# A DLRM tower on one core: U on 32x64 tiles of TensorE, layers 1 and 2 on 128x32 tiles, the late hot chunk on quads 3, 5 and 7, and one early one-hot matrix on ScalarE

## The chip, the core and the metric

The kernel runs on one core of a Trainium2 chip. The metric is the device time of one launch in microseconds (us), lower is better. Engines as they are named here: TensorE (PE; its weight loads are listed apart as PEld), VectorE (DVE), ScalarE (ACT), GpSimd (POOL) and SyncE (SP), which only issues transfers.

## What is computed

For 2048 rows of a batch, 40 embedding rows of 32 numbers are looked up (tables of 1000 to 125000 rows). For each of the 780 pairs of fields i < j a bilinear form is taken with its own 32x32 matrix. The 780 values and 16 dense ones go through a three-layer MLP. All in float32:

```python
e = stack([tbl_f[ids[:, f]] for f in range(40)], axis=1)      # 2048 x 40 x 32
z = einsum('bke,kef,bkf->bk', e[:, I], W, e[:, J])            # 2048 x 780
h = concatenate([z, dense_ctx], axis=1)                       # 2048 x 796
h = maximum(h @ W_top1 + b_top1, 0)                           # 512
h = maximum(h @ W_top2 + b_top2, 0)                           # 256
y = h @ W_top3                                                # 2048 x 1
```

## The kernel before

The batch is cut into 4 groups of 512 rows (the moving side of every matmul). The 40 fields are 10 chunks of 4 fields; a chunk is a tile e_t of 128 partitions (4 fields x 32) by 512. A pair of chunks is a quad: 50 quads per group, 200 in all, of which 20 are diagonal (a chunk with itself).

For one quad: `multiply` (lines 954 to 988) makes U, the moving chunk's fields times the matrices of their pairs. For each of the 4 fields r it takes the 32 partitions of e_t and a 32x128 weight tile into a PSUM bank of its own (line 986); the four run beside each other in the four row groups of the array. A diagonal quad does the same with 16 tiles of 32x32 (line 980). A float32 matmul is two instructions, each with its weight load. VectorE then multiplies U with the partner chunk in two products (line 853), and `add` (line 990) sums each product over 32 partitions by a matmul with ones on 128x32 tiles into z_ps (line 998). After 8 quads a z tile is full and ScalarE copies it to z_t.

Where e_t comes from: small tables (hot chunks: 4 in group 0, then 3, 3 and 2) are looked up by a matmul with one-hot matrices, one for each slice of 125 table rows. A step ("hot", h, kk) is slice kk of hot chunk h; h 0 to 3 are group 0's. The one-hot matrix is built by VectorE in one instruction (line 805) or by ScalarE in two (lines 720 and 723); there are 6 slots for them. Which slices ScalarE builds is listed in `ACT_EARLY`, `ACT_THEN` and a range (lines 170 to 177). `BUILD_QUADS` and `ACT_BUILDS` (lines 344 to 353) say behind which quad each one is built. The hot tables are split into bfloat16 parts by `first_parts` (ScalarE) and `last_parts` (VectorE); chunk 3's (the `LATE_CHUNK`) are split within the loop, at quads 2 and 3. The other chunks are gathered by GpSimd, 16 indirect transfers for a chunk (line 639), in the fixed order of `GATHER_LIST`, with 5 buffers; VectorE transposes each into e_t (`turn_rows`, line 816) once its rows have landed.

The order is written out by hand. `SIDE[n]` holds the steps placed on quad n (`place`, `place_pairs`, lines 262 to 269): hot slices, layer-1 and layer-2 steps of the group before, "early" layer-1 steps of the group itself, transposes ("turn"). All engines walk the same lists. TensorE's loop takes for each odd n: U of n, the steps of SIDE[n], U of n+1, the sums of n-1 and n, the steps of SIDE[n+1]. U of quad n waits for the first product of n-1. VectorE takes for each n: two products, transposes of SIDE[n], builds of quad n. Hot chunk 2's slices 6 to 9 are on quads 0 and 1, chunk 3's on quads 3, 5 and 7; chunk 3's e_t is first used by quad 8. The last gathered chunk of a group, 9, is first used by quad 40. Ahead of the loop, ScalarE builds (1, 4), copies e_t of hot chunks 0 and 1 when they are full, and builds (2, 5).

Layers 1 and 2 are 128x128 matmuls into shared_ps (lines 894 and 946), two or three to a side slot; the last group's stand behind the loop in a tail, with layer 1 in free banks of u_ps (`tail_layer1`, line 1024) and layer 2 at line 1045.

Of the kernel before, what the change touches and what calls it, by code (L numbers as in the profile page):

```python
# [13 lines left out]
P = 128  # L14
BATCH, FIELDS, E, DENSE = 2048, 40, 32, 16
# [151 lines left out]

ACT_EARLY = [(1, 4), (2, 5)]  # L170
ACT_THEN = [(3, 4), (3, 5), (3, 8)]
ACT_FIRST, ACT_LAST = (4, 3), (8, 7)


def on_act(h, kk):

    return (h, kk) in ACT_EARLY + ACT_THEN or ACT_FIRST <= (h, kk) <= ACT_LAST and kk % 2 == 1


def builds(n, act):  # L180
# [95 lines left out]
N_BEFORE = len(BEFORE)  # L276
BEFORE += turn(0, 1)
place(0, 0, hot_chunk(0, 2)[6:8])
place(0, 1, hot_chunk(0, 2)[8:])
place_pairs(0, 1, 3, hot_chunk(0, 3))  # L280
place_pairs(0, 4, 5, hot_chunk(1, 0))
place_pairs(0, 9, 4, hot_chunk(1, 1))
place_pairs(0, 13, 5, hot_chunk(1, 2))
# [37 lines left out]
for _g in range(1, GROUPS):  # L321
    place(_g - 1, 46, turn(_g, 1))
    if HOT[_g] < 3:
        place(_g, 0, turn(_g, 3))
    for _c, _q in [(4, 4), (5, 9), (6, 15), (7, 21), (8, 29), (9, 38)]:
        place(_g, _q, turn(_g, _c))


# [13 lines left out]


BUILD_QUADS = [0] * len(HOT_STEPS)
for _n in reversed(range(len(HOT_STEPS))):
    _ahead = HOT_QUADS[_n] - 2
    if _n + 1 < len(HOT_STEPS):
        _ahead = min(_ahead, BUILD_QUADS[_n + 1] - 1)
    BUILD_QUADS[_n] = max(_ahead, HOT_QUADS[_n - OH_SLOTS] if _n >= OH_SLOTS else -1, min(HOT_QUADS[_n], 0))


ACT_BUILDS = [max(HOT_QUADS[_n - OH_SLOTS] // 2 * 2 + 3, HOT_QUADS[_n] - 6)
              if on_act(_h, _kk) and (_h, _kk) not in ACT_EARLY else None for _n, (_, _h, _kk) in enumerate(HOT_STEPS)]
assert all(_at is None or _at % 2 == 1 and _at < _use for _at, _use in zip(ACT_BUILDS, HOT_QUADS))

FIRST_EARLY = min(quad_of(("early", 0, m, 0)) for m in range(N_M1) if early_tiles(0, m) > 0)
# [33 lines left out]
def dlrm_kernel(nc, tables, hot_tables, ids, ids_hot, ids_first, ids_half, dense_t, w_int, w1, w1_rest, b1, w2, b2,  # L390
                w3, out):
    with ExitStack() as ctx:
# [252 lines left out]
        def _(act):  # L645
# [78 lines left out]
                               ACT.Relu, bias=1.0, scale=-1.0).then_inc(s_hot_act, 1)  # L724

            first_parts(1)
            build(HOT_STEPS.index(("hot", *ACT_EARLY[0])))
            for step in BEFORE:
                side(step)
                if step[:2] == ("hot", 0) and is_last(step[1], step[2]):  # L730
                    first_parts(2)
            build(HOT_STEPS.index(("hot", *ACT_EARLY[1])))
            for step in SIDE[0]:
                side(step)
            for n in range(1, ALL_QUADS, 2):
# [31 lines left out]
        def _(dve):  # L767
# [57 lines left out]
            for n in range(N_BEFORE):  # L825
# [46 lines left out]
        def _(pe):  # L872
# [17 lines left out]
            def layer1(ps, g, m, t, start, stop):  # L890
                if t in DENSE_TILES:
                    pe.wait_ge(s_dense[t], 16 * sum(tile == t for tile, _ in DENSE_RUNS) * (g + 1))
                pe.wait_ge(s_z_out, g * Z_TILES + t + 1)
                return pe.matmul(ps, w1_sb[:, t, m * P:(m + 1) * P], z_t[:, z_slot(g, t), :],  # L894
                                 start=start, stop=stop)

            def layer3(g):

# [6 lines left out]
            def side(step):  # L905
# [34 lines left out]
                if step[0] == "layer2":  # L940
                    _, g, m, k = step
                    if k == 0:
                        pe.wait_ge(s_drained, use("layer2", g, m))
                        if g == 0:
                            pe.wait_ge(s_first_relu, sum(t > 0 for t in EARLY_TILES[g]))
                    mm = pe.matmul(shared_ps[:], w2_sb[:, k, m * P:(m + 1) * P], h1_sb[:, k, :],  # L946
                                   start=(k == 0), stop=(k == N_M1 - 1))
                    if k == N_M1 - 1:
                        mm.then_inc(s_filled, 1)
                if step[0] == "layer3":  # L950
# [3 lines left out]
            def multiply(n):  # L954
# [19 lines left out]
                if is_diagonal(q):  # L974
                    for r in range(FPC):
                        for s in range(FPC):
                            if n in RESTS and r == s:
                                continue
                            unit = unit_of(q, r, s)
                            mm = pe.matmul(u_ps[E * s:E * s + E, half_banks(n, unit), :],  # L980
                                           w_sb[E * r:E * r + E, q * P + E * s:q * P + E * s + E],
                                           e_t[E * r:E * r + E, e_slot(g, moving_chunk(q, unit)), :],
                                           start=True, stop=True)
                else:
                    for r in range(FPC):
                        mm = pe.matmul(u_ps[:, half_banks(n, r), :], w_sb[E * r:E * r + E, q * P:(q + 1) * P],  # L986
                                       e_t[E * r:E * r + E, e_slot(g, QUADS[q][0]), :], start=True, stop=True)
                mm.then_inc(s_u, 1)

            def add(n):  # L990
# [48 lines left out]
            for k in range(N_M1):  # L1039
# [2 lines left out]
                else:  # L1042
                    pe.wait_ge(s_mlp_relu, k + 1)
                for m in range(N_M2):
                    mm = pe.matmul(tail_layer2_ps(m), w2_sb[:, k, m * P:(m + 1) * P], h1_sb[:, k, :],  # L1045
                                   start=(k == 0), stop=(k == N_M1 - 1))
                    if k == N_M1 - 1:
                        mm.then_inc(s_mlp, 1)
            pe.wait_ge(s_mlp_relu, N_M1 - 1 + N_M2)
# [99 lines left out]
```

## Time and profile before

| | us |
|---|---|
| median of 3 runs | 653.39 (651.76 to 654.53) |
| the profiled execution | 654.41 |
| its span, first to last instruction | 652.6 |
| TensorE busy | 621.9 (95%) |
| VectorE busy | 549.7 (84%) |
| GpSimd busy | 441.2 (68%) |
| ScalarE busy | 151.4 (23%) |

How to read it: busy shares are means over the whole span. The order of reading is: which engine has no gaps in the steady part, what a quad is made of there, what the start waits for, and which engine keeps a pace of its own. A matmul's recorded end reaches beyond the start of the next one (they are pipelined), so the slot of a piece of work is read from start to start.

### The profile page before, as it was taken

The page shows a single profiled execution, that of the slowest core. Times are in us where ns is not written, and L with a number is a line of the kernel's source. Part 1 is how long each engine was busy: PE and PEld are TensorE (multiplying, and loading weights), DVE is VectorE, ACT ScalarE, POOL GpSimd, SP SyncE. Part 2 cuts the span into 40 slices and gives each one's busy share as a digit, 9 for nine tenths or more (in the row PEclk, how much of TensorE's full clock was granted, in tenths as well). Part 3 has the DMA queues.
Part 4 walks back from the last instruction along what each step waited for, and adds up shares of the span by engine and source line. Part 5 has one row for each costly group of instructions (what it writes and reads, how often), then busy time and mean ns, then how long its engine had stood idle before and what let it go on. Part 6 is the DMA issues. An engine that isn't in the chain of part 4 may idle for free. (4 is left out here: it accounts for less than half of the span.)

```text
span 652.6 us, 12174 instructions
## 1 busy us (share of the span) xinstructions
PE 621.9 (95%) x5242; PEld 188.4 (29%) x5242; DVE 549.7 (84%) x530; ACT 151.4 (23%) x136; POOL 441.2 (68%) x455
## 2 busy tenths in 40 slices
PE   9779989999989999999999999999999999999998
PEld 5213222222222222222222322322222222222333
DVE  7678999998888998799988998788998877888751
ACT  5536667800012620542010000000010000000003
POOL 6777777777777777777777777777777777740000
PEclk9788999999999999999999999999999999999999
DMA  6421610020011010001021000000011000000000
GB/s 206 150 70 38 243 47 14 14 79 15 14 22 22 16 46 14 15 14 46 13 53 24 15 14 14 14 15 14 13 19 26 15 15 15 14 10 1 1 1 0
DMA packets 19590, 22.69 MB, mean 35 GB/s; under 512 B 8632, under 2 KB 16392, under 8 KB 19280
## 3 DMA queue, kind: packets, MB, share of 16 engines
q0 software_dynamic: 14336, 7.37, 7.4%
q1 hardware_dynamic: 5040, 14.27, 6.5%
q8 instruction: 41, 0.67, 0.4%
q10 hardware_dynamic: 160, 0.28, 0.1%
q14 instruction: 13, 0.11, 0.1%
HBM read 21.04 MB, written 0.06 MB: 32 GB/s over the span
## 5 line engine op out<-in xcount | busy, mean ns | idle before, releaser
L853 DVE TENSOR_TENSOR prod<-u_ps,e_t 128x1024 f32<-128x1024 f32 x400 | 470.7, 1219 | 75.4 <-PE u_ps L986 47.2
L639 POOL DMA_INDIRECT rows<-tables,ids_sb x448 | 440.4, 983 | 137.8 <-issue 135.9
L986 PE MATMUL u_ps<-e_t,w_sb 32*128 32x512 f32 x1440 | 205.3, 639 | 15.4 <-DVE prod L853 14.1
L998 PE MATMUL z_ps<-prod,ones 128*32 128x512 f32 x1600 | 193.2, 599 | 0.0
L986 PEld LDWEIGHTS u_ps<-e_t,w_sb 32*128 32x128 f32 x1440 | 56.7, 183 | 147.8 <-DVE prod L853 121.0
L894 PE MATMUL shared_ps<-z_t,w_sb 128*128 128x512 f32 x190 | 93.9, 617 | 0.0
L998 PEld LDWEIGHTS z_ps<-prod,ones 128*32 128x32 f32 x1600 | 41.9, 109 | 137.0 <-DVE prod L853 72.4
L921 PE MATMUL shared_ps<-onehot,tab 125*32 125x512 bf16 x1074 | 72.5, 397 | 8.3 <-ACT e_t L661 4.6
L805 DVE TENSOR_SCALAR onehot<-idh,row_no 125x2048 bf16<-125x2048 f16 (+1 forms) x79 | 56.0, 732 | 4.5 <-PE shared_ps L921 4.5
L689 ACT COPY z_t<-z_ps 128x512 f32<-128x512 f32 x28 | 16.4, 584 | 184.7 <-PE z_ps L998 184.7
L720 ACT ACTIVATE far<-idh,row_no 125x2048 f16<-125x2048 f16 (+1 forms) x25 | 48.8, 1951 | 13.0 <-PE shared_ps L921 12.0
L894 PEld LDWEIGHTS shared_ps<-z_t,w_sb 128*128 128x128 f32 x190 | 32.4, 189 | 58.3 <-issue 54.5
L723 ACT ACTIVATE onehot<-far 125x2048 bf16<-125x2048 f16 (+1 forms) x25 | 46.5, 1859 | 0.8
L921 PEld LDWEIGHTS shared_ps<-onehot,tab 125*32 125x32 bf16 x1074 | 27.1, 100 | 64.2 <-issue 30.3
L653 ACT ACTIVATE h_sb<-shared_ps,b_sb 128x512 f32<-128x512 f32 x10 | 6.9, 688 | 120.4 <-PE shared_ps L971 103.0
L946 PE MATMUL shared_ps<-h_sb,w_sb 128*128 128x512 f32 x48 | 23.8, 618 | 1.2 <-ACT h_sb L649 1.2
L980 PE MATMUL u_ps<-e_t,w_sb 32*32 32x512 f32 x568 | 23.6, 625 | 1.2 <-DVE prod L853 1.1
L821 DVE STREAM_TRANSPOSE e_t<-rows 128x512 f32<-128x512 f32 x28 | 19.7, 702 | 0.0
L661 ACT COPY e_t<-shared_ps 128x512 f32<-128x512 f32 x12 | 7.0, 581 | 42.1 <-PE shared_ps L921 42.1
L664 ACT COPY h_sb<-shared_ps 128x512 f32<-128x512 f32 x5 | 2.9, 585 | 56.4 <-PE shared_ps L894 56.4
L670 ACT ACTIVATE h_sb<-shared_ps,b_sb 128x512 f32<-128x512 f32 x6 | 4.1, 687 | 43.8 <-PE shared_ps L946 43.8
L946 PEld LDWEIGHTS shared_ps<-h_sb,w_sb 128*128 128x128 f32 x48 | 8.1, 189 | 16.0 <-issue 14.1
(50 smaller groups left out, 106.7 us busy)
## 6 DMA issues: line engine op xcount, KB each, us to landing
rows<-tables,ids_sb POOLq DMA_INDIRECT x448
idh<-ids_half SPq DMA_DIRECT2D x10, 512.0 KB
w_sb<-w SPq DMA_DIRECT2D x1, 1792.0 KB
w_sb<-w_int SPq DMA_DIRECT2D x1, 1152.0 KB, 7.2
w_sb<-w_int SPq DMA_DIRECT2D x1, 896.0 KB, 8.5
z_t<-z_t SPq DMA_DIRECT2D x48, 16.0 KB
w_sb<-hot_tables SPq DMA_DIRECT2D x1, 640.0 KB, 7.0
w_sb<-w_int SPq DMA_DIRECT2D x1, 640.0 KB, 6.3
```

The costliest lines, as they stand in the source:

```text
L639: pool.indirect_dma_start(out=rows[:, slot, t, :], out_offset=None, in_=tables, in_offset=bass.IndirectOffsetOnAxis(ap=ids_sb[:, at:at + 1 ...
L720: act.activation(far[:HOT_P, f:, :], idh[:HOT_P, h % IDH_SLOTS, f:, :], ACT.Abs, bias=row_no[:HOT_P, kk:kk + 1], scale=-1.0).then_inc(s_ne ...
L723: act.activation(onehot[:HOT_P, n % OH_SLOTS, f:, :], far[:HOT_P, f:, :], ACT.Relu, bias=1.0, scale=-1.0).then_inc(s_hot_act, 1)
L805: dve.tensor_scalar(onehot[:HOT_P, n % OH_SLOTS, f:, :], idh[:HOT_P, h % IDH_SLOTS, f:, :], row_no[:HOT_P, kk:kk + 1], None, ALU.is_equal) ...
L821: dve.transpose(e_t[:, e_slot(g, c), :], rows[:, slot, :, :].rearrange("p t e -> p (t e)")).then_inc(s_turned, 1)
L853: dve.tensor_tensor(prod[:, n % PROD_SLOTS, 2 * half:2 * half + 2, :], u_ps[:, bank:bank + 2, :], e_i, ALU.mult).then_inc(s_prod, 1)
L894: return pe.matmul(ps, w1_sb[:, t, m * P:(m + 1) * P], z_t[:, z_slot(g, t), :], start=start, stop=stop)
L921: mm = pe.matmul(shared_ps[E * f:E * f + E, :], parts(c, part)[:, at:at + E], onehot[:HOT_P, n % OH_SLOTS, f, :], start=(kk == 0 and part ...
L946: mm = pe.matmul(shared_ps[:], w2_sb[:, k, m * P:(m + 1) * P], h1_sb[:, k, :], start=(k == 0), stop=(k == N_M1 - 1))
L980: mm = pe.matmul(u_ps[E * s:E * s + E, half_banks(n, unit), :], w_sb[E * r:E * r + E, q * P + E * s:q * P + E * s + E], e_t[E * r:E * r + ...
L986: mm = pe.matmul(u_ps[:, half_banks(n, r), :], w_sb[E * r:E * r + E, q * P:(q + 1) * P], e_t[E * r:E * r + E, e_slot(g, QUADS[q][0]), :], ...
L998: mm = pe.matmul(z_ps[E * unit:E * unit + E, :], ones[:, E - FPC - FPC * pos:2 * E - FPC - FPC * pos], prod[:, n % PROD_SLOTS, unit, :], s ...
```

## The change

U of a quad that isn't diagonal is taken as eight matmuls on 32x64 tiles (`COLS` = 64) instead of four on 32x128. Layers 1 and 2 are taken as four matmuls on 128x32 tiles for each one on 128x128, in the tail too. The late chunk's ten slices are placed as 2, 4 and 4 on quads 3, 5 and 7 instead of 4, 3 and 3. ScalarE builds (2, 5), then (3, 2), (3, 5) and (3, 7) at quads 1, 3 and 5; VectorE builds (1, 4). Two of VectorE's builds, (2, 6) and (2, 7), stand ahead of the loop, behind the first transpose. By the new lists VectorE builds two matrices at quad 0, two at quad 1, two at quad 3 and three at quad 5, where it built eight at quad 0, one at 3 and one at 5 (before) for these chunks. In the last group the transpose of chunk 9 is placed on quad 39 instead of 38.

```diff
+COLS = 2 * E
-ACT_EARLY = [(1, 4), (2, 5)]
-ACT_THEN = [(3, 4), (3, 5), (3, 8)]
+ACT_EARLY = [(2, 5)]
+ACT_THEN = {(3, 2): 1, (3, 5): 3, (3, 7): 5}
 ACT_FIRST, ACT_LAST = (4, 3), (8, 7)
...
 place(0, 0, hot_chunk(0, 2)[6:8])
+FIRST_BUILDS = N_BEFORE + 2
 place(0, 1, hot_chunk(0, 2)[8:])
-place_pairs(0, 1, 3, hot_chunk(0, 3))
+place(0, 3, hot_chunk(0, 3)[:2])
+place(0, 5, hot_chunk(0, 3)[2:6])
+place(0, 7, hot_chunk(0, 3)[6:])
...
-    for _c, _q in [(4, 4), (5, 9), (6, 15), (7, 21), (8, 29), (9, 38)]:
+    for _c, _q in [(4, 4), (5, 9), (6, 15), (7, 21), (8, 29), (9, 38 if _g < LAST else 39)]:
...
-for _n in reversed(range(len(HOT_STEPS))):
+for _n in reversed(range(FIRST_BUILDS, len(HOT_STEPS))):
     _ahead = HOT_QUADS[_n] - 2
-    if _n + 1 < len(HOT_STEPS):
+    if _n + 1 < len(HOT_STEPS) and HOT_STEPS[_n][1] != LATE_CHUNK:
         _ahead = min(_ahead, BUILD_QUADS[_n + 1] - 1)
-    BUILD_QUADS[_n] = max(_ahead, HOT_QUADS[_n - OH_SLOTS] if _n >= OH_SLOTS else -1, min(HOT_QUADS[_n], 0))
+    BUILD_QUADS[_n] = max(_ahead, HOT_QUADS[_n - OH_SLOTS], min(HOT_QUADS[_n], 0))
+BUILD_QUADS[:FIRST_BUILDS] = [-1] * FIRST_BUILDS
...
             first_parts(1)
-            build(HOT_STEPS.index(("hot", *ACT_EARLY[0])))
             for step in BEFORE:
                 side(step)
                 if step[:2] == ("hot", 0) and is_last(step[1], step[2]):
                     first_parts(2)
-            build(HOT_STEPS.index(("hot", *ACT_EARLY[1])))
+            build(HOT_STEPS.index(("hot", *ACT_EARLY[0])))
...
             turn_rows(0)
+            for n in range(N_BEFORE, FIRST_BUILDS):
+                build(n)
...
-                return pe.matmul(ps, w1_sb[:, t, m * P:(m + 1) * P], z_t[:, z_slot(g, t), :],
-                                 start=start, stop=stop)
+                for at in range(0, P, E):
+                    mm = pe.matmul(ps[at:at + E, :], w1_sb[:, t, m * P + at:m * P + at + E], z_t[:, z_slot(g, t), :],
+                                   start=start, stop=stop)
+                return mm
+            def layer2(ps, m, k):
+                for at in range(0, P, E):
+                    mm = pe.matmul(ps[at:at + E, :], w2_sb[:, k, m * P + at:m * P + at + E], h1_sb[:, k, :],
+                                   start=(k == 0), stop=(k == N_M1 - 1))
+                return mm
...
                     for r in range(FPC):
-                        mm = pe.matmul(u_ps[:, half_banks(n, r), :], w_sb[E * r:E * r + E, q * P:(q + 1) * P],
-                                       e_t[E * r:E * r + E, e_slot(g, QUADS[q][0]), :], start=True, stop=True)
+                        for at in range(0, P, COLS):
+                            mm = pe.matmul(u_ps[at:at + COLS, half_banks(n, r), :],
+                                           w_sb[E * r:E * r + E, q * P + at:q * P + at + COLS],
+                                           e_t[E * r:E * r + E, e_slot(g, QUADS[q][0]), :], start=True, stop=True)
```

## Rows read from the trace of the kernel before

**Rows 1.** The page: busy us, share of the span and instructions of each engine.

```profile
PE 621.9 (95%) x5242; PEld 188.4 (29%) x5242; DVE 549.7 (84%) x530; ACT 151.4 (23%) x136; POOL 441.2 (68%) x455
```

**Rows 2.** Costliest groups: busy us, mean ns, then idle ahead and its releaser.

```profile
L853 DVE TENSOR_TENSOR prod<-u_ps,e_t 128x1024 f32<-128x1024 f32 x400 | 470.7, 1219 | 75.4 <-PE u_ps L986 47.2
...
L986 PE MATMUL u_ps<-e_t,w_sb 32*128 32x512 f32 x1440 | 205.3, 639 | 15.4 <-DVE prod L853 14.1
```

**Rows 3.** Timeline of TensorE, steady pair: start us, us, what, count.

```profile
538.24 1.14 PE L986 MATMUL u_ps<-e_t,w_sb 32*128 32x512 f32 x8
539.31 1.99 PE L894 MATMUL shared_ps<-z_t,w_sb 128*128 128x512 f32 x4
541.23 1.14 PE L986 MATMUL u_ps<-e_t,w_sb 32*128 32x512 f32 x8
542.29 1.92 PE L998 MATMUL z_ps<-prod,ones 128*32 128x512 f32 x16
544.15 1.14 PE L986 MATMUL u_ps<-e_t,w_sb 32*128 32x512 f32 x8
```

**Rows 4.** Timeline cut to second rounds of U, and one whole diagonal quad.

```profile
538.77 0.61 PE L986 MATMUL u_ps<-e_t,w_sb 32*128 32x512 f32 x4
...
61.22 1.14 PE L980 MATMUL u_ps<-e_t,w_sb 32*32 32x512 f32 x32
...
61.67 0.69 PE L980 MATMUL u_ps<-e_t,w_sb 32*32 32x512 f32 x16
```

**Rows 5.** Timeline of the start; in brackets the idle ahead and its releaser.

```profile
17.24 2.00 ACT L720 ACTIVATE far<-idh,row_no 125x2048 f16<-125x2048 f16 x1 [2.77 <-PE shared_ps L921]
...
21.71 8.01 PE L921 MATMUL shared_ps<-onehot,tab 125*32 125x512 bf16 x96 [3.94 <-ACT e_t L661]
...
35.01 1.14 PE L986 MATMUL u_ps<-e_t,w_sb 32*128 32x512 f32 x8
...
38.59 4.64 DVE L805 TENSOR_SCALAR onehot<-idh,row_no 125x2048 bf16<-125x2048 f16 x8
39.39 1.49 PE L921 MATMUL shared_ps<-onehot,tab 125*32 125x512 bf16 x24 [3.24 <-DVE onehot L805]
...
49.71 1.14 PE L986 MATMUL u_ps<-e_t,w_sb 32*128 32x512 f32 x8 [1.88 <-DVE prod L853]
...
68.09 1.14 PE L986 MATMUL u_ps<-e_t,w_sb 32*128 32x512 f32 x8 [0.74 <-issue]
```

**Rows 6.** Timeline: gathers (L639), the transfer that waits for them, transposes (L821).

```profile
23.49 1.32 POOL L639 DMA_INDIRECT rows<-tables,ids_sb  x1 [0.30 <-issue]
...
26.26 0.81 SPq L554 DMA_DIRECT2D w_sb<-w_int  x2
...
529.90 0.70 DVE L821 STREAM_TRANSPOSE e_t<-rows 128x512 f32<-128x512 f32 x1
...
538.92 0.94 POOL L639 DMA_INDIRECT rows<-tables,ids_sb  x1 [0.30 <-issue]
...
545.36 2.36 DVE L853 TENSOR_TENSOR prod<-u_ps,e_t 128x1024 f32<-128x1024 f32 x2 [0.57 <-PE u_ps L986]
547.63 0.70 DVE L821 STREAM_TRANSPOSE e_t<-rows 128x512 f32<-128x512 f32 x1
...
578.86 0.94 POOL L639 DMA_INDIRECT rows<-tables,ids_sb  x1 [0.30 <-issue]
...
597.41 0.70 DVE L821 STREAM_TRANSPOSE e_t<-rows 128x512 f32<-128x512 f32 x1
```

**Rows 7.** Timeline of TensorE where the tail begins.

```profile
628.12 1.16 PE L980 MATMUL u_ps<-e_t,w_sb 32*32 32x512 f32 x32
629.21 1.07 PE L998 MATMUL z_ps<-prod,ones 128*32 128x512 f32 x8
630.21 1.98 PE L894 MATMUL shared_ps<-z_t,w_sb 128*128 128x512 f32 x4
```

**Rows 8.** Busy us by stretch, then TensorE's granted clock (of 1), DMA share, GB/s.

```profile
20.50:27.00 6.50, 5.29 (x52) 2.04 (x56) 3.20 (x4) 2.61 (x4) 4.98 (x6) 0.50 0.16 40
```

More of the change, by code:

```diff
@@ L165, in slice_no @@
     return sum(hot_slices(c) for _, c in HOT_LIST[:h]) + kk
-ACT_EARLY = [(1, 4), (2, 5)]
-ACT_THEN = [(3, 4), (3, 5), (3, 8)]
+ACT_EARLY = [(2, 5)]
+ACT_THEN = {(3, 2): 1, (3, 5): 3, (3, 7): 5}
 ACT_FIRST, ACT_LAST = (4, 3), (8, 7)
 def on_act(h, kk):
-    return (h, kk) in ACT_EARLY + ACT_THEN or ACT_FIRST <= (h, kk) <= ACT_LAST and kk % 2 == 1
+    return (h, kk) in ACT_EARLY or (h, kk) in ACT_THEN or ACT_FIRST <= (h, kk) <= ACT_LAST and kk % 2 == 1
 def builds(n, act):
@@ L344 @@
 BUILD_QUADS = [0] * len(HOT_STEPS)
-for _n in reversed(range(len(HOT_STEPS))):
+for _n in reversed(range(FIRST_BUILDS, len(HOT_STEPS))):
     _ahead = HOT_QUADS[_n] - 2
-    if _n + 1 < len(HOT_STEPS):
+    if _n + 1 < len(HOT_STEPS) and HOT_STEPS[_n][1] != LATE_CHUNK:
         _ahead = min(_ahead, BUILD_QUADS[_n + 1] - 1)
-    BUILD_QUADS[_n] = max(_ahead, HOT_QUADS[_n - OH_SLOTS] if _n >= OH_SLOTS else -1, min(HOT_QUADS[_n], 0))
-ACT_BUILDS = [max(HOT_QUADS[_n - OH_SLOTS] // 2 * 2 + 3, HOT_QUADS[_n] - 6)
-              if on_act(_h, _kk) and (_h, _kk) not in ACT_EARLY else None for _n, (_, _h, _kk) in enumerate(HOT_STEPS)]
+    BUILD_QUADS[_n] = max(_ahead, HOT_QUADS[_n - OH_SLOTS], min(HOT_QUADS[_n], 0))
+BUILD_QUADS[:FIRST_BUILDS] = [-1] * FIRST_BUILDS
+ACT_BUILDS = [None if (_h, _kk) in ACT_EARLY or not on_act(_h, _kk) else ACT_THEN[_h, _kk] if (_h, _kk) in ACT_THEN
+              else max(HOT_QUADS[_n - OH_SLOTS] // 2 * 2 + 3, HOT_QUADS[_n] - 6) for _n, (_, _h, _kk) in enumerate(HOT_STEPS)]
 assert all(_at is None or _at % 2 == 1 and _at < _use for _at, _use in zip(ACT_BUILDS, HOT_QUADS))
@@ L945, in side @@
                             pe.wait_ge(s_first_relu, sum(t > 0 for t in EARLY_TILES[g]))
-                    mm = pe.matmul(shared_ps[:], w2_sb[:, k, m * P:(m + 1) * P], h1_sb[:, k, :],
-                                   start=(k == 0), stop=(k == N_M1 - 1))
+                    mm = layer2(shared_ps[:], m, k)
                     if k == N_M1 - 1:
@@ L1044, in _ @@
                 for m in range(N_M2):
-                    mm = pe.matmul(tail_layer2_ps(m), w2_sb[:, k, m * P:(m + 1) * P], h1_sb[:, k, :],
-                                   start=(k == 0), stop=(k == N_M1 - 1))
+                    mm = layer2(tail_layer2_ps(m), m, k)
                     if k == N_M1 - 1:
```

## The prediction

> **What bounds the kernel now.** I read the page's busy shares first, then its groups by line, then the timeline of one steady pair of quads, the timeline of the start, and last the rows of the gathers. The busy shares [rows 1] name TensorE (95%) ahead of VectorE (84%) and GpSimd (68%), and GpSimd is idle only in the last tenth or so, behind its last gather. The groups [rows 2] show what a quad costs: 8 instructions for U (1440 for 180 quads) and two products of 1.22 us. In the steady pair [rows 3] TensorE has no gap: U starts at 538.24, layer 1 at 539.31, the next U at 541.23, the sums of both quads at 542.29, the next U at 544.15. So a U takes a slot of 1.07, two layer-1 matmuls 1.92, two sums 1.86, the pair 5.91 us; VectorE waits some 0.6 for U in each quad [rows 6]. TensorE sets the pace there. In pairs with hot slices VectorE has builds between its products, and there it sets the pace at times: U waits for products 14.1 us in the whole kernel [rows 2]. The first 70 us are neither: [rows 5] show TensorE waiting 3.94 us for ScalarE's copy of e_t and 3.24 for VectorE's one-hots, quad 0 starting at 35.01 and quad 8 only at 68.09. And there is a pace of its own in the kernel, the gathers: in group 3 GpSimd issues one each 1.25 us and waits for nobody [rows 6], so no gain elsewhere brings a gathered chunk forward.
>
> **U on 32x64 tiles.** A U now has 8 concurrent tiles instead of 4, 16 instructions instead of 8. The cost of a slot can be taken apart. On 32x128 tiles the second round of matmuls starts at 538.77, 0.53 after the first [rows 3, 4]; on 32x32 tiles (a diagonal quad) it starts at 61.67 after 61.22, 0.45 [rows 4]. The difference of 0.08 is that of loading 128 against 32 columns before anything can flow; 64 columns should save 0.053 of it. Against that stands the stagger: the second round of 16 tiles ends 0.69 after it began, that of 4 tiles 0.61, so about 0.007 per tile more, and four more tiles cost 0.027. Both quads come out at 1.14 from first start to last end, the diagonal with the short load and the long stagger, the other the reverse; 32x64 lies between and has half of each: 1.07 less 0.053 plus 0.027, an estimate of 1.04, 0.03 saved. Both ends: 0.02 lost, as a diagonal quad of 1.16 shows [rows 7], and 0.05 saved, the shorter load with no stagger. I take 0.03 since it lies between two measured neighbours by terms that both show. There are 180 such quads; some 7 lie in the start and some 25 are paced by VectorE alone; before quad 21 of group 3 some 120 are worth 3.5 us, after it 26 are worth 0.75.
>
> [...]
>
> **Layers 1 and 2 on 128x32 tiles.** The sums already run on 128x32 tiles, with as many instructions in a slot (16) as two layer matmuls would then have: 1.86 against 1.92 [rows 3]. I take 0.055 for a slot with a layer step, whether it has two matmuls or three; ends 0 and 0.08. Counted on the timeline, 43 such slots lie between quad 37 of group 0 and quad 21 of group 3 (2.4 us), 12 behind it (0.66). In the tail layer 1 stands beside sums without a U between: at 629.21, 630.21, 635.6 and 636.6 the shape changes three times (the first of them [rows 7]). A round of matmuls is 0.43; the two rounds of one quad's sums fill 0.86 and the next shape starts after 1.00, then spends 0.1 on its first load (1.98 for four rounds and their end, on single tiles): about 0.2 for each of two changes to 128x128 and 0.1 for the one back, 0.5 in all if equal shapes need no change. Ends 0 and 0.6.
>
> **ScalarE's early matrix.** [...] With that matrix on VectorE (one build more, 0.66 a piece) the copy can be at 17.8, and hot chunk 1's slices begin at 18.4 instead of 21.7. The rest of the chain moves with it: (2,5) on ScalarE, can begin once e_t of hot chunk 1 is copied, and quad 0 starts at 29 to 32 instead of 35.01. It can't start before the first gather has landed and been transposed, about 27. Gain 3 to 6.
>
> **Late chunk on quads 3, 5, 7.** Two builds move before the loop, behind turn_rows(0), and the lump of 8 builds that VectorE makes behind quad 0 (38.59, 4.64 us [rows 5]) becomes 2, 2, 3 and 3 (ScalarE's own, at quads 1, 3, 5, beside). From U of quad 0 to U of quad 3 now 14.7 us pass (35.01 to 49.71 [rows 5]). VectorE has two builds fewer to do in it before quad 1's products and four fewer in all before quad 3, 0.6 each; against this two of quad 1's builds stand with last_parts(3) right ahead of quad 2's products, which U of quad 3 waits for. I estimate 11.7, 3 less. ScalarE's build of (3,2) is queued ahead of its copy of hot chunk 2's e_t, which nobody needs before quad 3. Quads 3 to 8 keep their 18.4 us (49.71 to 68.09), less one at most. In sum quad 8 starts 4 to 10 us earlier; I take 8. Upper and lower end are the same chain with TensorE at full or at half clock, and with all or half of the moved builds hidden.
>
> **The gathers take most of it back.** Before quad 21 of group 3 the sum is 8 + 3.5 + 2.4 = 14 us. But VectorE's transposes wait for rows. The transposes of group 3 placed on quads 15 and 21 start at 529.90 and 547.63 [rows 6]. The last gather instruction for the one at quad 21 is 32 instructions ahead of the last of all (578.86), the row at 538.92, ending at 539.86. When the data have landed I bound by the first gather: its last instruction ended at 24.81 and the transfer that waits for it left SyncE's queue at 26.26 [rows 6], 1.45 later. So the transpose can't start before 541.3 and can gain 6.3 us, no more. (The one on quad 15, by the same count 16 gathers or 20.0 us earlier, has 8.6: it binds too, but this one is later and tighter. The last, at 597.41, has 16.) TensorE has a slack of 0.4 there (the transpose ends at 548.33, the next product's half 1.22 later, and by the pitch of [rows 3] the U that needs it starts at 550.0), so the schedule comes out 6.7 us ahead. Everything above 6.7 is waited away at these transposes. Behind them: 0.75 + 0.66 + 0.5 = 1.9.
>
> **The last transpose on quad 39.** Chunk 9 is first used by U of quad 40. With the transpose behind quad 39's products, U of 40 must wait for product start (1.2 behind U of 39), two products (2.27, by 545.36 to 547.63 [rows 6]), 0.70 and 0.06 of wake-up: 4.2 us behind U of 39, where TensorE is ready after 2.9. That costs 1.3 us of TensorE. On quad 38 it cost nothing (its rows landed 16 us before 597.41). I find no cover: TensorE sets the pace there. Ends 0 and 1.4.
>
> **Sum.** 6.7 + 1.9 - 1.3 = 7.3 us. The profiled execution took 654.41 (span 652.6, 1.8 around it), 1.0 above the median of 653.39. I take the middle, 653.9, as base: 646.6 us.
>
> **Rivals.**
> (a) The clock falls at the last gate. Behind the wait on quad 15 the schedule is 9.0 us ahead, gains 0.4 by quad 21, and 6.3 are allowed: VectorE waits some 3 us, TensorE 0.4 less. Behind the gap of 3.94 us TensorE ran at half clock for over 6 us [rows 5, 8]. Half clock for 3 to 4 us would lose 1.7: 648.3. For it: the gap's size. Against: a fall at an earlier transpose would slow the stretch up to quad 21 and so shrink the last gap.
> (b) The transpose on quad 39 costs nothing, or the landing takes less than 1.45: 645.3 and below, 644 with both.
> (c) U on 32x64 gives nothing, the start gives all: the gate still binds (8 + 2.4 > 6.7), only 0.75 is missing: 647.4. The start gives nothing, U all: 5.9 + 1.9 - 1.3, 647.4. Neither gives anything: 2.4 + 1.2 - 1.3 = 2.3, 651.6.
> (d) The gathers come later. Sixteen take 20.0 us in group 3 [rows 6]. They have no slack against one another, so if VectorE's builds, which now fall elsewhere, stretch them by 1 to 3 us, the end moves by as much: 648 to 650.
> (e) Slower than before: the two column tiles of one row group do not load beside each other, and the U slot grows. Up to the gate there are 8 + 2.4 us to lose over some 147 quads, behind it 26 quads more: it decides from a slot of 1.14, 0.07 above now. If the second column tile waited for a whole round pair, 0.85 for each of 180 quads: some 800 us. Against it: the diagonal quads put four column tiles in each row group and start all 16 within 0.1 us [rows 4]. [...]
>
> **How the numbers follow.** The forecast 0.35; (a) 0.2; (b) 0.15; (c) one part missing 0.08, both 0.07; (d) 0.1; (e) 0.05. The range is 644.0 to 650.0: it leaves out (e), the double miss and the far ends of (b). A measurement of this kernel tells about 0.5% (3.3 us) from no change. Faster by more than that: 0.86; within: 0.09, the double miss and the far end of (d); slower: 0.05.
>
> **What would show it.** U slots of 1.04 and layer slots of 1.86 on the timeline. Quad 8 at 58 to 64. A wait of VectorE for the DMA of rows ahead of the transposes at quads 9, 15, 21 of group 3, the last starting near 541. A gap of 1.3 on TensorE ahead of U of quad 40. Equal spacing in the tail. The forecast is wrong if no transpose waits for rows, or if the U slot is above 1.09.

## The result and the profile after

Over 18 executions of each kernel the median went from 653.87 to 650.24 us: a ratio of 0.9948, interval 0.9936 to 0.9961. The forecast was 646.6 and the range began at 644.0 and ended at 650.0, so the change gained 3.6 us where 7.3 were expected. The profiled execution took 650.97 us, 3.4 less than the one of before, with a span of 649.1, 3.5 less.

The page of the changed kernel: busy us, then two groups of instructions (busy, mean ns, idle ahead and its releaser), which answer to [rows 1, 2].

```profile
PE 611.4 (94%) x7492; PEld 156.0 (24%) x7492; DVE 549.8 (85%) x531; ACT 147.5 (23%) x134; POOL 440.2 (68%) x455
...
L859 DVE TENSOR_TENSOR prod<-u_ps,e_t 128x1024 f32<-128x1024 f32 x400 | 470.0, 1216 | 76.7 <-PE u_ps L1002 44.1
...
L1002 PE MATMUL u_ps<-e_t,w_sb 32*64 32x512 f32 x2880 | 202.2, 617 | 27.8 <-DVE prod L859 18.8
```

TensorE is busy 10.5 us less (3.1 of it in these U), but the idle time ahead of these U grew by 12.4, from 15.4 to 27.8 us: what TensorE saves it waits away itself. The timeline of a steady pair, answering to [rows 3], shows that the saving per slot is real:

```profile
532.48 1.11 PE L1002 MATMUL u_ps<-e_t,w_sb 32*64 32x512 f32 x16
533.52 1.92 PE L1015 MATMUL z_ps<-prod,ones 128*32 128x512 f32 x16
535.37 1.11 PE L1002 MATMUL u_ps<-e_t,w_sb 32*64 32x512 f32 x16
536.42 1.92 PE L902 MATMUL shared_ps<-z_t,w_sb 128*32 128x512 f32 x16
538.27 1.11 PE L1002 MATMUL u_ps<-e_t,w_sb 32*64 32x512 f32 x16
```

A U takes 1.04 to 1.05, sums and layers 1.85 each, a pair 5.79 (before 5.91). Where the saving goes is seen in the timeline of TensorE at the start of group 3, of the changed kernel:

```profile
479.27 1.16 PE L994 MATMUL u_ps<-e_t,w_sb 32*32 32x512 f32 x32
480.36 1.92 PE L902 MATMUL shared_ps<-z_t,w_sb 128*32 128x512 f32 x16
482.21 1.11 PE L1002 MATMUL u_ps<-e_t,w_sb 32*64 32x512 f32 x16
483.25 1.92 PE L1015 MATMUL z_ps<-prod,ones 128*32 128x512 f32 x16
485.44 1.12 PE L1002 MATMUL u_ps<-e_t,w_sb 32*64 32x512 f32 x16 [0.27 <-DVE prod L859]
486.49 1.92 PE L902 MATMUL shared_ps<-z_t,w_sb 128*32 128x512 f32 x16
490.78 1.12 PE L1002 MATMUL u_ps<-e_t,w_sb 32*64 32x512 f32 x16 [2.36 <-issue]
```

The same stretch on VectorE, and what SyncE's queue does in it:

```profile
484.17 2.35 DVE L859 TENSOR_TENSOR prod<-u_ps,e_t 128x1024 f32<-128x1024 f32 x2 [1.13 <-issue]
489.41 2.35 DVE L859 TENSOR_TENSOR prod<-u_ps,e_t 128x1024 f32<-128x1024 f32 x2 [2.88 <-remote]
...
480.02 10.65 SPq L575 DMA_DIRECT2D z_t<-z_t  x16
```

From U at 485.44 to the next at 490.78 pass 5.34 us where a slot pair takes 2.90. The products of the U at 485.44 start only at 489.41, 3.97 behind it; in steady pairs the distance is 1.2. The next U follows from that: it waits for the first of these products, which takes 1.22 and so ends at 490.63, and starts 0.15 later. The "issue" in its row hides this wait; for the U at 485.44 the row names it, with 0.05 between the product's end (484.17 + 1.22) and its start. All this lies within the 10.65 us in which SyncE's queue issues 16 small transfers (16 KB each), which copy the last input tile of a finished group to the other partition groups (`spread_rest`, behind groups 0, 1 and 2). The kernel before has the same 16 transfers; in its profiled execution the same place looks like this (timeline of TensorE, then SyncE's queue, of the kernel before):

```profile
487.14 1.14 PE L986 MATMUL u_ps<-e_t,w_sb 32*128 32x512 f32 x8
488.22 1.92 PE L998 MATMUL z_ps<-prod,ones 128*32 128x512 f32 x16
490.07 1.14 PE L986 MATMUL u_ps<-e_t,w_sb 32*128 32x512 f32 x8
491.14 1.98 PE L894 MATMUL shared_ps<-z_t,w_sb 128*128 128x512 f32 x4
493.06 1.14 PE L986 MATMUL u_ps<-e_t,w_sb 32*128 32x512 f32 x8
...
484.89 10.65 SPq L570 DMA_DIRECT2D z_t<-z_t  x16
```

No stall there. To read all kernels by one measure, take each profiled execution's lead: by how many us the first product of a quad starts earlier than in the kernel before. Each column is one place; 0.8 is quad 8 of group 0. The transfers run in quads 1 to 4 of groups 1 to 3, that is between 0.49 and 1.4, 1.49 and 2.4, 2.49 and 3.4.

```
                  0.8  0.49   1.4  1.49   2.4  2.49   3.4  3.19  3.22  3.49
after             7.9   6.9   4.4   5.2   3.4   4.8   1.8   2.7   3.1   3.0
u_only            1.3   0.4   0.6   0.5  -0.6  -0.1  -0.3   0.1   0.1   0.8
layers_only       0.1   0.4   0.0   0.5   0.0   1.2  -0.8   0.0   0.1   0.9
start_only        7.5   7.3   7.3   7.3   7.3   7.3   7.3   7.3   6.2   6.7
after_t38         7.6   7.0   4.4   5.1   2.6   3.9   0.8   1.9   2.0   3.5
start_layers      8.3   8.6   4.6   5.0   4.5   5.5   4.5   5.3   5.4   6.2
start_u64         7.8   7.3   7.5   7.6   6.4   6.9   6.7   7.0   7.0   7.8
start_late        8.1   7.9   7.9   7.9   7.9   8.1   8.1   8.1   4.7   6.6
after_rest4late   7.8   7.0   4.4   4.8   5.0   5.7   5.8   6.6   6.8   8.2
after_calm        9.6   9.4   9.4   9.6   9.6  10.3  10.3  10.7   7.9   9.7
start_late_t22    7.3   7.3   7.3   7.3   7.3   7.3   7.3   7.3   7.3   8.7
after_calm_t22    8.4   8.3   8.3   8.5   8.5   9.2   9.2   9.6  10.0  11.4
start_noisy       8.2   8.0   5.4   5.5   5.3   5.4   2.3   2.8   2.8   2.8
```

The changed kernel loses 2.5, 1.8 and 3.0 in the three stretches with transfers; some 0.5 of each comes back in the two quads behind it.

### The profile page after: what moved, and what is told of

Same layout as the page of the kernel before. It is cut to its first block and busy times, and to the rows that moved or that the text cites. A ratio compares the mean times of both kernels' runs of the same rounds, so it can differ in the third digit from the quotient of the medians.

```text
span 649.1 us, 16670 instructions
## 1 busy us (share of the span) xinstructions
PE 611.4 (94%) x7492; PEld 156.0 (24%) x7492; DVE 549.8 (85%) x531; ACT 147.5 (23%) x134; POOL 440.2 (68%) x455
## 5 line engine op out<-in xcount | busy, mean ns | idle before, releaser
L1002 PE MATMUL u_ps<-e_t,w_sb 32*64 32x512 f32 x2880 | 202.2, 617 | 27.8 <-DVE prod L859 18.8
L902 PE MATMUL shared_ps<-z_t,w_sb 128*32 128x512 f32 x760 | 91.2, 598 | 0.0
L1002 PEld LDWEIGHTS u_ps<-e_t,w_sb 32*64 32x64 f32 x2880 | 42.7, 130 | 165.7 <-DVE prod L859 130.2
L936 PE MATMUL shared_ps<-onehot,tab 125*32 125x512 bf16 x1074 | 68.7, 383 | 2.2 <-DVE onehot L809 1.3
L725 ACT ACTIVATE far<-idh,row_no 125x2048 f16<-125x2048 f16 (+1 forms) x24 | 46.8, 1949 | 15.5 <-PE shared_ps L936 14.7
L728 ACT ACTIVATE onehot<-far 125x2048 bf16<-125x2048 f16 (+1 forms) x24 | 44.6, 1858 | 0.8
L902 PEld LDWEIGHTS shared_ps<-z_t,w_sb 128*32 128x32 f32 x760 | 20.2, 109 | 66.3 <-issue 62.2
L908 PE MATMUL shared_ps<-h_sb,w_sb 128*32 128x512 f32 x192 | 23.1, 598 | 1.4 <-ACT h_sb L654 1.4
L985 PE MATMUL shared_ps<-z_t,w_rest_sb 32*32 32x512 f32 x72 | 9.5, 599 | 0.0
```

The source lines that it names most:

```text
L725: act.activation(far[:HOT_P, f:, :], idh[:HOT_P, h % IDH_SLOTS, f:, :], ACT.Abs, bias=row_no[:HOT_P, kk:kk + 1], scale=-1.0).then_inc(s_ne ...
L728: act.activation(onehot[:HOT_P, n % OH_SLOTS, f:, :], far[:HOT_P, f:, :], ACT.Relu, bias=1.0, scale=-1.0).then_inc(s_hot_act, 1)
L902: mm = pe.matmul(ps[at:at + E, :], w1_sb[:, t, m * P + at:m * P + at + E], z_t[:, z_slot(g, t), :], start=start, stop=stop)
L908: mm = pe.matmul(ps[at:at + E, :], w2_sb[:, k, m * P + at:m * P + at + E], h1_sb[:, k, :], start=(k == 0), stop=(k == N_M1 - 1))
L936: mm = pe.matmul(shared_ps[E * f:E * f + E, :], parts(c, part)[:, at:at + E], onehot[:HOT_P, n % OH_SLOTS, f, :], start=(kk == 0 and part ...
L1002: mm = pe.matmul(u_ps[at:at + COLS, half_banks(n, r), :], w_sb[E * r:E * r + E, q * P + at:q * P + at + COLS], e_t[E * r:E * r + E, e_slot ...
```

## Experiments: one part at a time

**U alone.** The kernel before with U on 32x64 tiles.

```diff
-                        mm = pe.matmul(u_ps[:, half_banks(n, r), :], w_sb[E * r:E * r + E, q * P:(q + 1) * P],
+                        for at in range(0, P, COLS):
+                            mm = pe.matmul(u_ps[at:at + COLS, half_banks(n, r), :],
+                                           w_sb[E * r:E * r + E, q * P + at:q * P + at + COLS],
```

> The kernel before, with U on 32x64 tiles and nothing else changed. Theory A (late completions): the U slot is 1.04 instead of 1.07, worth 0.03 in the some 150 quads where TensorE sets the pace (3 to 4 us with the end), but in the three stretches in which SyncE issues 16 transfers z_t to z_t (quads 1 to 6 of groups 1, 2, 3) the products start 1 to 3 us late behind one or two U; two of these give back 5 to 6 us. Time 655 to 657, slower than before by 1 to 3. Theory B (the shape is innocent, the stalls come from where the earlier start puts things): no such stalls, 650 to 651.

Measured: 655.93 us beside 653.43, ratio 1.0043 (1.0021 to 1.0066). U on narrow tiles alone makes the kernel slower, by 2.5 us. Its executions run from 653.6 to 657.5. The profiled one is the fastest of the six and loses only 1.1 in the second stretch, so most of what the others lose is in no trace.

**Layers alone.** The kernel before with `layer1` and `layer2` cut into four 128x32 matmuls.

> The kernel before, with layers 1 and 2 on 128x32 tiles and nothing else changed. Both theories on U: 43 + 12 layer slots at 1.86 instead of 1.91 and 0.5 in the tail, 3.5 us less, 650.3. If the late completions come from the number of instructions on TensorE and not from U's shape, part of the stalls shows here too and it is 652 to 654. The gathers don't bind (a lead of 2.4 at quad 21 of group 3).

Measured: 652.08 beside 653.43, ratio 0.9976 (0.9959 to 0.9993). A gain of 1.4, where 3.5 was forecast; in its profiled execution the lead falls by 2.0 between 2.49 and 3.4.

**The start alone.** Hot slices, their builds and ScalarE's matrix as changed; U and layers as before, the last transpose on quad 38.

> The kernel before, with the changed placement of hot slices and one-hot builds alone (U, layers and the last transpose as before). Theory A: quad 8 is 8 us earlier and the lead stays whole through the stretches of 16 transfers, up to the transposes that wait for rows in group 3: 6.7 to 7.1 us less, 646.5 to 647.5, with VectorE waiting for rows at quad 21 of group 3. Theory B: the stalls of 2 to 3 us stand behind quads 2 to 4 of groups 1, 2 and 3 here as well, a lead of 2 to 4 us is left, 650 to 652, and nobody waits for rows.

Measured: 647.19 beside 653.43, ratio 0.9912 (0.9884 to 0.9940): 3 us better than the whole change. The lead of 7.3 goes through all three stretches whole and meets the wait for gathered rows in group 3, as VectorE's timeline shows:

```profile
541.52 0.71 DVE L825 STREAM_TRANSPOSE e_t<-rows 128x512 f32<-128x512 f32 x1 [1.10 <-DMA rows<-tables,ids_sb]
```

**The transpose.** The changed kernel, `(9, 38 if _g < LAST else 39)` back to `(9, 38)`.

> The changed kernel with the last transpose of the last group back on quad 38. The gap of 1.28 us ahead of U of quad 40 goes and nothing takes its place, since its rows landed 16 us before: 1.3 us less than the changed kernel, 648.9 against 650.2. If the placement on quad 39 paid for itself elsewhere, no difference.

Measured: 649.44 beside 653.43, ratio 0.9937 (0.9916 to 0.9957). The gap of 1.28 us ahead of U of quad 40 is gone; the stalls in the three stretches remain. The median is 0.8 below that of the changed kernel, less than the times of either scatter, so the times alone don't show the 1.3. Timeline of TensorE around that U, first in the changed kernel, then with the transpose on quad 38:

```profile
594.11 1.92 PE L902 MATMUL shared_ps<-z_t,w_sb 128*32 128x512 f32 x16
597.32 1.12 PE L1002 MATMUL u_ps<-e_t,w_sb 32*64 32x512 f32 x16 [1.28 <-DVE e_t L825]
```

```profile
594.99 1.92 PE L902 MATMUL shared_ps<-z_t,w_sb 128*32 128x512 f32 x16
596.84 1.11 PE L1002 MATMUL u_ps<-e_t,w_sb 32*64 32x512 f32 x16
```

These four point at U's tiles. Two kernels on top of start_only, each with one of the two narrow shapes, test that.

**Start and layers**, U wide.

> The new start and the 128x32 layers, U kept on its four 32x128 tiles, last transpose on quad 38: one edit away from after_t38 (U) and one from start_only (layers). Theory A (what the change loses comes from U's eight 32x64 tiles while SyncE moves the 16 pieces of a finished input tile): U's completion stays within 0.7 us of its last matmul in those stretches, the lead over the kernel before stays at 7 or more until group 3, the transpose ahead of quad 21 of group 3 waits for its rows as in start_only (so that the lead there is 6 to 6.7), and behind it 12 layer slots at 0.055 and the tail add 1.2: about 646.0, 1.2 below start_only. Theory B (any cut into more matmuls loses it, the layers' as well): the lead falls by 1 to 3 us around the transfers and the time is 648 to 649.5, above start_only.

Measured: 648.74 beside 653.31, ratio 0.9929 (0.9912 to 0.9945). Theory A in that form falls: without one narrow U the lead drops by 4.0 in the first stretch. Timeline of TensorE, start_layers:

```profile
180.43 1.15 PE L994 MATMUL u_ps<-e_t,w_sb 32*32 32x512 f32 x32 [0.51 <-DVE prod L859]
181.51 1.93 PE L902 MATMUL shared_ps<-z_t,w_sb 128*32 128x512 f32 x16
185.49 1.14 PE L1001 MATMUL u_ps<-e_t,w_sb 32*128 32x512 f32 x8 [2.05 <-issue]
```

**Start and U**, layers whole.

> The new start and U on 32x64 tiles, layers kept whole, last transpose on quad 38. Theory A: it carries the whole loss, as U alone did (2.5 us slower than before): lead 7.5 at quad 8 of group 0, about 6 at its end, then 1.3 to 2.5 lost in each of three stretches with the 16 transfers, 1 to 3 at quad 20 of group 3, and 650 to 652. Theory B (the loss needs both cuts, or is that of the layers): the lead stays above 6 and the time is 646.5 to 647.5.

Measured: 650.76 beside 653.31, ratio 0.9963 (0.9940 to 0.9986), with single executions from 646.99 to 652.96. The profiled execution is that of 646.99, and in it only 1.2 are lost, in the second stretch. So a late stretch is a matter of chance in each execution; one trace can't rule it out, and the scatter of the times is a second reading of it. The six of u_only spread over 4.0 us, those of start_u64 over 6.0, while 17 executions of the kernel before in one set lie within 1.8.

## Experiments: the transfers and the place

**Fewer transfers.** after_t38, with 4 instead of 16 transfers behind groups 1 and 2, so that the first stretch is the control. The kernel leaves out part of the copying: the output that depends on the missing copies is stale, so it is an experiment and not a way out. (4 transfers behind group 0 as well was set down first and has no time: partitions of z_t would be read that nothing had written.)

```diff
-                for r in range(FPC):
+                for r in range(FPC if g == 0 else 1):
                     for u in range(FPC):
                         sp.dma_start(z_t[E * r + REST * u:E * r + REST * u + REST, SPREAD_SLOT, :],
                                      z_t[E * u:E * u + REST, REST_SLOT, :]).then_inc(s_rest, 16)
...
-                    pe.wait_ge(s_rest, 16 * FPC * FPC * (RESTS[n][0] + 1))
+                    pe.wait_ge(s_rest, 16 * FPC * (FPC + RESTS[n][0]))
```

> The changed kernel with its last transpose on quad 38; the 16 transfers that copy the finished last input tile are whole behind group 0 and only 4 (those to partition group 0) behind groups 1 and 2. This leaves out part of the spreading of the later groups' last 8 input rows, whose share of the output is then stale. The runs so far show that a late stretch does not come in every execution nor only with U's small tiles, so the theory is now: PE's completions and its next instructions come late while the 16 transfers run, the more often the more matmuls there are. By it the stretch at 182 to 191 us stays as likely as before (1 to 4 lost), those near 332 and 480 us shrink to under 0.5 each, the scatter of the times shrinks, and the median is 646.5 to 648 beside 649.4 of after_t38. Rival (the transfers only stand beside it: count of instructions and their loading decide): the later stretches are as in after_t38, 649 to 650.

Measured: 645.34 beside 653.43, ratio 0.9866 (0.9848 to 0.9885), 4.1 below after_t38, and the four executions lie within 1.9. The timeline of TensorE in the first stretch and in the third, with the queue's row of each (16 and 4 transfers):

```profile
185.09 1.12 PE L1002 MATMUL u_ps<-e_t,w_sb 32*64 32x512 f32 x16
186.13 1.92 PE L1015 MATMUL z_ps<-prod,ones 128*32 128x512 f32 x16
188.95 1.12 PE L1002 MATMUL u_ps<-e_t,w_sb 32*64 32x512 f32 x16 [0.90 <-issue]
190.00 1.92 PE L902 MATMUL shared_ps<-z_t,w_sb 128*32 128x512 f32 x16
193.69 1.12 PE L1002 MATMUL u_ps<-e_t,w_sb 32*64 32x512 f32 x16 [1.77 <-DVE prod L859]
...
182.11 10.80 SPq L575 DMA_DIRECT2D z_t<-z_t  x16
...
481.40 1.11 PE L1002 MATMUL u_ps<-e_t,w_sb 32*64 32x512 f32 x16
482.45 1.92 PE L1015 MATMUL z_ps<-prod,ones 128*32 128x512 f32 x16
484.30 1.12 PE L1002 MATMUL u_ps<-e_t,w_sb 32*64 32x512 f32 x16
485.35 1.92 PE L902 MATMUL shared_ps<-z_t,w_sb 128*32 128x512 f32 x16
487.20 1.11 PE L1002 MATMUL u_ps<-e_t,w_sb 32*64 32x512 f32 x16
...
479.21 2.65 SPq L575 DMA_DIRECT2D z_t<-z_t  x4
```

With 16 transfers the two pairs of slots take 3.86 and 4.74 and the lead falls by 2.6; with 4 they take 2.90 each and nothing falls. The transfers are one half of the cause.

**Wide tiles in the stretches only.** after_t38 with U and layers on their old shapes in the first 8 quads of groups 1 to 3. `PLACE[0]` is the quad that is being worked on.

```diff
+def wide(n):
+    return n >= N_QUADS and n % N_QUADS < 8
...
-                for at in range(0, P, E):
+                cols = P if wide(PLACE[0]) else E
+                for at in range(0, P, cols):
...
+                    cols = P if wide(n) else COLS
```

> The changed kernel with its last transpose on quad 38, but in the first 8 quads of groups 1 to 3, where the 16 transfers run, U on 32x128 and the layers on 128x128 tiles, as before. If many small matmuls during the transfers are the loss: no completion over 1.3 us late near 182, 332 and 480 us beyond those of start_only, lead 6.5 to 8 up to group 3, the wait for gathered rows at quad 21 of group 3 caps it at about 6.7, then 1.9 gained to the end: 645.3 to 646.5 and a scatter like that of start_only and start_late. If what loses sits elsewhere (for instance small tiles ahead of the stretch, or loading of instructions): 648 to 649.5.

Measured: 644.60 beside 653.43, ratio 0.9862 (0.9845 to 0.9878), four executions within 1.0. All 16 transfers run and nothing is lost. That is read from the leads within the trace; the 4.8 us below after_t38 are a weaker reading, since this trace is 2.0 further ahead at quad 8 of group 0 for another reason, TensorE's clock there (below), though the gate at quad 21 took 2.8 again.

**Narrow tiles in the stretches only.** after_calm reversed: `return n < N_QUADS or n % N_QUADS >= 8`.

> The reverse of after_calm: the new start and last transpose on quad 38, U and layers on their wide tiles everywhere but in the first 8 quads of groups 1 to 3, where both are on the narrow ones, while the 16 transfers run. If narrow tiles during the transfers are the loss and enough for it: lead 7.3 to 8 in group 0, then 1 to 4 lost at the start of each of groups 1 to 3 in most executions, 1.5 to 4 at quad 20 of group 3, 649 to 651, with a scatter of 2 or more. If the many narrow matmuls elsewhere are needed as well: 647 to 647.8, as start_only.

Measured: 652.40 beside 653.50, ratio 0.9987 (0.9971 to 1.0002), twelve executions from 650.05 to 655.48. 24 quads on narrow tiles cost 5.2 us against start_only, which is the whole gain of the new start but about 1 us. Timeline of VectorE in the third stretch:

```profile
483.63 2.35 DVE L866 TENSOR_TENSOR prod<-u_ps,e_t 128x1024 f32<-128x1024 f32 x2 [1.16 <-issue]
488.23 2.36 DVE L866 TENSOR_TENSOR prod<-u_ps,e_t 128x1024 f32<-128x1024 f32 x2 [2.25 <-remote]
```

Taking away either the transfers or the narrow tiles removes the loss, and the narrow tiles in that place alone bring it: that settles where it comes from.

## Experiments: what is left after the stretches

**Narrow tiles at the end.** start_only, U and layers narrow from quad 22 of group 3 on (`LATE = LAST * N_QUADS + 22`).

> The new start, last transpose on quad 38, and the narrower tiles of U and of both layers only from quad 22 of group 3 on, where the transpose ahead of quad 21 and the last of the transfers lie behind. If the small tiles are harmless where no such transfers run and the gain of a slot is as forecast: 27 U slots at 0.03 (0.8), 12 layer slots at 0.055 (0.66) and the tail (0.5) below start_only, so about 645.3 (645.0 to 646.0). If the small tiles gain nothing at the end either (completion later by what the slot is shorter): 647.0, as start_only.

Measured: 646.46 beside 653.31, ratio 0.9885 (0.9867 to 0.9904). Its profiled execution gains 1.9 from quad 22 to 49 (4.7 to 6.6), of which 0.5 comes back with wide tiles too (start_only, 6.2 to 6.7), while the gate of the gathered rows took 3.4. VectorE's timeline at that gate:

```profile
542.97 0.71 DVE L827 STREAM_TRANSPOSE e_t<-rows 128x512 f32<-128x512 f32 x1 [3.35 <-DMA rows<-tables,ids_sb]
```

**The gate a quad later**, on start_late and on after_calm: `(7, 21)` becomes `(7, 21 if _g < LAST else 22)`.

> start_late with the transpose of the chunk that binds moved from quad 21 to quad 22 of group 3 (the chunk is first multiplied at quad 23). In start_late the lead fell from 8.1 to 4.7 at quads 21 and 22, where the transpose waited for its rows (0.3 us and 0.9 us behind their landing), and grew to 6.6 by the end. If the rows are the limit: at quad 22 they have landed over 2 us before, the fall is only what a transpose one quad ahead of its use costs (1.3 us, as the last one on quad 39 did), and the time is 644.0 to 645.0, 1.5 to 2.4 below start_late. If VectorE's and PE's order there is the limit instead: 646.0 to 646.8, no gain.

> after_calm with the transpose of the chunk that binds moved from quad 21 to 22 of group 3, as in start_late_t22. In after_calm the lead fell from 10.7 at quad 19 to 7.9 at quad 22, where the transpose waited for its rows, and was 9.7 at the end. At quad 22 the rows have landed some 2 us before, so if the wait was all of the fall: the lead keeps 10.7 there and ends near 12, 642.2 to 643.5. If another chunk's rows take its place (the chunk before it was turned 0.4 us behind its landing): half of it or nothing, 643.5 to 644.6.

Measured: 644.69 beside 653.43, ratio 0.9858 (0.9841 to 0.9875), and 642.77 beside 653.50, ratio 0.9836 (0.9823 to 0.9848). Both keep their lead through the gate; the second is the fastest kernel here, 7.5 us below the changed one. The two transposes in their timelines, start_late_t22 and after_calm_t22, have no wait ahead of them:

```profile
543.34 0.70 DVE L827 STREAM_TRANSPOSE e_t<-rows 128x512 f32<-128x512 f32 x1
```

```profile
540.63 0.70 DVE L832 STREAM_TRANSPOSE e_t<-rows 128x512 f32<-128x512 f32 x1
```

The price of 1.3 expected for a transpose one quad ahead of its use did not come: the lead went from 7.3 to 7.3 and from 9.6 to 10.0. Chunk 7 is first multiplied at quad 23 and chunk 9 at quad 40, the one odd and the other even, so they stand differently in the order of a pair; whether that makes the difference was not tried.

## Why the prediction was wrong, step by step

**U on 32x64: the slot right, its worth wrong.** The slot measures 1.04 (forecast 1.04), and the slowdown of rival (e) did not come: 16 matmuls, each with its weight load, stand in that slot. The terms it was put together from are in the traces. A weight load takes 183 ns on 32x128 tiles, 103 on 32x32 and 130 on 32x64, so 53 are saved (page of before: busy us, mean ns, idle ahead and its releaser; the loads of the diagonal quad of [rows 4]: min/median/max ns, first and last start; page of the changed kernel):

```profile
L986 PEld LDWEIGHTS u_ps<-e_t,w_sb 32*128 32x128 f32 x1440 | 56.7, 183 | 147.8 <-DVE prod L853 121.0
...
L980 PEld LDWEIGHTS u_ps<-e_t,w_sb x32: 101/103/105, 61.2 to 61.3; 32*32 32x32 f32 x32
...
L1002 PEld LDWEIGHTS u_ps<-e_t,w_sb 32*64 32x64 f32 x2880 | 42.7, 130 | 165.7 <-DVE prod L859 130.2
```

The second round starts 0.53, 0.45 and 0.48 behind the first (532.96 behind 532.48 in the changed kernel), which is each time the load and 0.35. A second round of 4, 8 and 16 tiles lasts 0.61, 0.63 and 0.69, and its tiles start 0.007 apart. But "before quad 21 of group 3 some 120 are worth 3.5 us" is the step that failed, in two ways. First, it priced U by a slot of the steady stretch and asked nothing of the other work of the chip in the same microseconds: three times 16 transfers stand beside it, and there VectorE hears of a finished U up to 2.8 us later than otherwise. I had looked at how late U's products start only in the steady pair. Second, even undisturbed the term is too large: from quad 8 of group 0 to quad 19 of group 3 the lead of after_calm grows by 1.1, for U and layers together, where 3.5 + 2.4 was written. Narrow tiles stood in all but 24 of these quads. U is the larger miss: with the first 8 quads of each group left aside, the lead of u_only falls by 0.7 over the same way, most of it in group 0, and that of layers_only grows by 1.6. Where TensorE never waits the slot pays what was forecast (u_only gains 0.27 from quad 8 to 19 of group 3). In group 0, between quads 8 and 49, TensorE's idle time ahead of U is 4.2 before and 5.7 in u_only: in pairs where VectorE sets the pace a shorter slot becomes a wait, and I had counted too few of these.

**Layers on 128x32.** The slot is 1.85 (forecast 1.86). The term of 2.4 up to the gate suffers from the first fault: narrow layers alone lose in the stretches too, and layers_only gave 1.4 of 3.5 in all. Behind the gate, where neither fault applies, U and layers give 1.4 from quad 22 to 49 in both kernels whose transpose does not wait (7.3 to 8.7 and 10.0 to 11.4), as forecast with 0.75 + 0.66. The tail: the diagonal U stands at 625.12 against 628.12, 3.0 ahead, and the span ends 3.5 ahead, so 0.5, as forecast.

**The start: right.** Quad 8's U starts at 60.21 instead of 68.09, 7.9 earlier (taken 8, said 58 to 64). Part of it is chance: TensorE waits 3.45 us ahead of quad 3 and its clock falls or not. First the busy times by window of the changed kernel (TensorE's granted clock is the third number from the end), then the timeline of the two U behind that wait:

```profile
20.50:27.00 6.50, 5.25 (x100) 2.36 (x96) 6.46 (x9) 4.42 (x4) 4.98 (x6) 1.00 0.34 96
38.40:42.40 4.00, 1.63 (x16) 0.33 (x16) 3.44 (x3) 3.97 (x3) 3.08 (x4) 0.68 0.08 14
```

```profile
40.77 2.01 PE L1002 MATMUL u_ps<-e_t,w_sb 32*64 32x512 f32 x16 [3.45 <-DVE prod L859]
...
45.39 1.72 PE L1002 MATMUL u_ps<-e_t,w_sb 32*64 32x512 f32 x16
```

The half clock of [rows 8] is gone from 20.5 to 27, and another stretch of half clock begins in the new wait (0.50 from 40.77 to 45.39). In after_calm, which is the same up to the end of group 0, the same wait was followed by a U of 1.12, at full clock (1.00 from 37 to 50), and quad 8 came 9.6 earlier.

```profile
40.67 1.12 PE L1013 MATMUL u_ps<-e_t,w_sb 32*64 32x512 f32 x16 [3.45 <-DVE prod L866]
```

**The gather gate: right as a mechanism, not reached.** Forecast: the transpose at quad 21 of group 3 can't start before 541.3. start_only, with 7.3 of lead, started it at 541.52 behind a wait for rows. The changed kernel came with 2.7 of lead and started it at 544.67 with no wait:

```profile
542.39 2.35 DVE L859 TENSOR_TENSOR prod<-u_ps,e_t 128x1024 f32<-128x1024 f32 x2 [0.54 <-PE u_ps L1002]
544.67 0.70 DVE L825 STREAM_TRANSPOSE e_t<-rows 128x512 f32<-128x512 f32 x1
```

So "everything above 6.7 is waited away" had nothing above 6.7 to take; the gate did not shield the sum from the stalls, since they came to more than the margin. The gathers are also not as fixed as I wrote. The last gather of that chunk starts between 537.0 and 539.8 us in the timelines (538.92 before [rows 6]; 537.37 in after_calm, 539.13 in start_only, 539.67 in start_late). From its end to the transpose that waited for it pass 1.45 in start_only and 1.50 in after_calm, as forecast, but 2.35 in start_late, whose gate opened only at 542.97. The pitch of 1.25 and the 20 us for sixteen hold.

**The last transpose: right.** 1.28 of gap for 1.3 forecast.

**The sum.** Written: 6.7 + 1.9 - 1.3 = 7.3. Measured in the profiled execution: 7.9 from the start, 7.3 lost in the three stretches, 2.1 net gained outside them up to quad 19 of group 3, where the lead is 2.7 (1.4 of the 2.1 is what comes back right behind the stalls, so the slots gave only 0.7), 1.6 gained and 1.3 lost behind it, and 0.5 in the tail: 3.5 on the span, 3.4 on the time. None of the rivals named this mechanism. (c) had the nearest effect, U worth nothing, but priced it at 647.4, because it let a part give nothing and never less than nothing.

## What to carry over

Before cutting a matmul into more and smaller ones, look at what else runs in each stretch: beside a burst of 16 transfers of 16 KB narrow tiles cost up to 4.0 us a stretch here (start_layers; the changed kernel lost 2.5, 1.8 and 3.0), so keep wide tiles there and narrow ones elsewhere. A slot's saving counts only in quads where TensorE sets the pace; count them one by one rather than by the share of the kernel. And compare the scatter of the times with that of the kernel before: here a wider one (6.0 us in start_u64 against 1.8) was the mark of a loss that comes by chance and may be missing from the one profiled execution.

## What the runs showed of the hardware

Each float32 matmul of these kernels is two instructions in the traces, each with a weight load: U's 720 matmuls on 32x128 tiles are 1440 instructions and 1440 loads on the page of before, its 1440 on 32x64 tiles 2880 and 2880 on that of the changed kernel. The tiles of one round run beside each other: the four of the U at 538.24 start within 0.02 us of one another and take 0.69 each, the 16 of the diagonal quad at 61.22 start within 0.10 and take 0.61 (before).

While SyncE's queue issued 16 transfers within SBUF (10.7 us), the products waiting for a U started up to 4.0 us behind it instead of 1.2. With 4 transfers (2.65 us) it did not happen. With wide tiles for both U and layers in these stretches they were at most 0.6 late (the traces of before, start_only, start_late, after_calm and the two with the gate a quad later); with one of the two narrow they were up to 2.5 late, narrow layers alone included (layers_only, start_layers).

What is late is the signal of the finished matmul, and not the supply of instructions to TensorE. The matmuls behind that U start on time (486.49 behind 485.44 in the changed kernel). The semaphore event that tells of the U is recorded at 489.38, 3.41 behind the start of its last matmul where 0.67 is usual, and the products start 0.02 later. And in every such stretch of every trace the next U starts 0.05 to 0.15 behind the end of the product that it waits for, as in undisturbed pairs. Nor does it go with how much code is loaded: the packets of the instruction queue rose from 41 to 59 with the change, but after_calm has 57 of them and no late signal, start_noisy 43 and late ones. Why the signal is late the traces don't tell, since a matmul's end is modelled in them. That stays open, as does whether fewer and larger transfers would do as well as wide tiles.
